# Thought stage rebuilt with fillers behind its means, and sample 0 ahead of sample 1 at the start of the second layer, on eight cores

## The chip, the cores and the metric

The kernel runs on the 8 cores of one Trainium2 chip. Two dies have four cores each. The batch of 16 samples is split over the cores, two samples per core, and the cores exchange nothing. The time of a run is that of its slowest core, in microseconds (us).

## The reference, cut to what matters

Two decoder layers on x (16, 128, 512) and a context of the same shape. Each sublayer's result is added to its input and normalised without a learned scale (eps 1e-5). The parts on which the change touches:

```
# layer 0: latent attention -> x1; cross attention -> x2; thought feed-forward:
x_norm  = layer_norm(x2, in_gamma, in_beta)                  # eps 1e-6
thought = x_norm[:, -1, :] @ agg_w + agg_b                   # last token alone, 512
for _ in range(4):
    t = layer_norm(thought, pn_gamma, pn_beta)
    thought = thought + (gelu(t @ d1_w + d1_b) @ d2_w + d2_b)    # 512 -> 2048 -> 512
gate = sigmoid(x2 @ gate_w + gate_b)                         # every token
out  = layer_norm(x2 + gate * (thought @ bc_w + bc_b), out_gamma, out_beta)
x3   = norm(x2 + out)
# layer 1: attention (16 heads), a recurrence over the tokens, and a feed-forward with
# ternary weights: w / mean|w| of its row, rounded, clipped to -1, 0, 1
```

## The kernel before, in words

Each core runs four blocks of code, one after another. A barrier of all engines lies between two blocks, so a block ends with the last instruction of its slowest engine, and a transfer of the next block is issued only behind it. All orders are written out by hand; the engines meet through semaphores. In the profile PE is TensorE, DVE is VectorE, ACT is ScalarE, POOL is GpSimd and SP issues the transfers.

**Cross attention** (lines 500 to 823) takes 16 double steps of scores, softmax, transposes and weighted values. Each two of them end a pair of heads whose output projection is added to `x2`. Behind the last one of a sample (`last_add`) VectorE takes the moments (L768, L770), GpSimd the reciprocal deviation (`reciprocal_deviation`: a small TENSOR_SCALAR on L89 and a power on L91), and VectorE normalises (L774).

**Thought** (lines 832 to 1321) works on the last token of both samples, kept by feature, as columns of small tiles. TensorE first turns `x2` into `xT` (L1045, kept in the space of `x1`). A first norm follows: a mean by a product with `mean_of` (L1049), `xc`, its square, the variance (L1052), GpSimd's power, three small operations of VectorE to `tT`, then the square matrix `agg` (`square`, L1009). ScalarE copies each half of the product to `parts` (`keep_parts`, L1131), with the sums of its rows. Four steps follow, l = 1 to 4, and each does this:

- `sum_parts` (L1001) adds the four partial rows of the product and turns them back by feature; `picked` (L1237) and `means` (L1065) give the mean of the new thought from the row sums,
- `centre` on VectorE: `th`, `mu`, `xc`, `sq`, `tT`; TensorE's product for the variance (L1070),
- the up projection, 64 instructions (L1080), in two halves; ScalarE copies them to `h` (L1158), TensorE turns them (L1089),
- VectorE multiplies by the deviation and adds the bias (`z`, L1274), ScalarE takes Gelu (L1161), and the down projection follows, 64 instructions (L1101).

Beside that chain each step makes a quarter of layer 1's ternary weights. Two buffers take rows of `w1` and `w2` by transfer (`rows`, L950 and L953). ScalarE sums their absolute values: `sum1` (L1141), four instructions, and `sum2` (L1147). VectorE takes scales and rounds, w1 in `round1` (L1186, ahead of the activations) and w2 in `round2` (L1190, at the step's end); GpSimd narrows each to bf16 (`narrow`, L985); TensorE transposes in groups of eight (`turn_ternary`, L1039) and VectorE clips them into place (`keep_ternary`, L1199 and L1203). ScalarE has this order at the start: `sum1(0)`, then `keep_parts(0)`. TensorE's transposes of w2 stand between the turned halves and the down projection, those of w1 behind the down projection. The gate product of every token (`gate`, L1024, 16 pieces in all, each two instructions) fills gaps of TensorE in the first norm and in steps one and two; VectorE adds the gate's bias (`gated`, L1214). At the end the square matrix `bc` gives one row for each sample, spread over the tokens (L1121), and VectorE writes it to `half` with its bias (L1321).

**The second layer** (lines 1350 to 1889) writes each sample's program as a generator that yields names of parts; `take_turns` merges the two by the list `ORDER`, on every engine. Its first parts: ScalarE's tanh of the gate (L1609), GpSimd's `x2 + ob` (L1696), VectorE's gated sum (L1747), `+ x2` (L1749), moments (L1729, L1731), `centred` (L1754), `x2sum` (L1757), moments again, `x3` (L1762). GpSimd then adds `bo` to x3 (L1703). TensorE turns x3 (L1475) and makes queries and keys (L1491). Before the change both samples go through each part in turn: mix 0, mix 1, mixed_norm 0, mixed_norm 1, norm3 0, norm3 1.

## Time and profile before

| | |
|---|---|
| runs | 468.93, 488.41, 467.28 us; median 468.93 |
| profiled execution | 470.1 us, of which the slowest core (core 3) spans 468.1 |
| spans of the eight cores | 462.7 to 468.1 us, mean granted clock 0.909 to 0.913 |
| busy, slowest core | TensorE 383.4 us (82%), VectorE 252.2 (54%), ScalarE 184.8 (39%), GpSimd 98.6 (21%) |
| thought stage | from 254.7 to 329.4 us of the span |
| second layer up to its query products | from 329.4 to 345.8 us |

A busy share tells little here: in the thought stage each engine waits for another every microsecond. A timeline row has the start in the span and the duration, both in us, the engine, the line, the operation and its operands, and in brackets how long the engine was idle before it and what ended that. A row with x64 stands for 64 instructions in a row, with the time from the first to the end of the last.

### The profile page before, as it was taken

The numbers are of one execution on the slowest core, as the hardware profiler recorded it, in microseconds if no ns is written. First come the engines' busy times: TensorE is split into PE (matmuls) and PEld (weight loads), VectorE is DVE, ScalarE is ACT, GpSimd is POOL, SyncE is SP. The second block draws the span as 40 slices with busy tenths as digits, with TensorE's granted clock in tenths as the row PEclk, the third lists the DMA queues.
The fourth block names the chain that finished last, engine by engine and source line by source line (L and its number), as shares of the span: only waits on it lengthen the run. The fifth ranks groups of instructions, "written<-read, shape, count | busy, mean of one in ns | idle before, by whom it ended". The sixth has DMA issues, their size and how long they took to land. (4 is left out here: it accounts for less than half of the span.)

```text
span 468.1 us, 6701 instructions; the slowest of 8 cores (462.7 to 468.1 us)
## 1 busy us (share of the span) xinstructions
PE 383.4 (82%) x2428; PEld 238.1 (51%) x2428; DVE 252.2 (54%) x557; ACT 184.8 (39%) x500; POOL 98.6 (21%) x176
## 2 busy tenths in 40 slices
PE   5989999998799999999975899998269797256554
PEld 5667767764244444445342666665159473254122
DVE  0135343433486675667541247764834743899763
ACT  2324322230276555656541463531221830902361
POOL 1101211111044424243421043331540001010001
PEclk9899999999899999999998799988759887578788
DMA  7997000000599500000000993500560000000001
GB/s 191 251 291 270 2 1 0 0 1 1 170 306 321 218 1 1 0 1 0 1 1 6 302 304 93 189 30 28 188 216 1 1 1 0 0 2 0 0 1 45
DMA packets 9463, 40.21 MB, mean 86 GB/s; under 512 B 1988, under 2 KB 3160, under 8 KB 6872
## 3 DMA queue, kind: packets, MB, share of 16 engines
q1 hardware_dynamic: 8600, 39.63, 27.2%
q8 instruction: 20, 0.33, 0.3%
q10 hardware_dynamic: 832, 0.17, 0.2%
q14 instruction: 11, 0.09, 0.1%
HBM read 39.26 MB, written 0.53 MB: 85 GB/s over the span
## 5 line engine op out<-in xcount | busy, mean ns | idle before, releaser
L817 POOL TENSOR_SCALAR px<-px,xinv 128x512 f32<-128x512 f32 x64 | 43.1, 691 | 75.4 <-DVE xinv L738 75.4
L683 ACT ACTIVATE px<-xs,xmax 128x512 f32<-128x512 f32 x64 | 43.7, 687 | 32.0 <-DVE xmax L733 32.0
L733 DVE TENSOR_REDUCE xmax<-xs 128x1 f32<-128x512 f32 x64 | 41.0, 683 | 26.9 <-PE xs L625 26.9
L633 PEld LDWEIGHTS xt<-identf,px 128*128 128x128 f32 x256 | 28.5, 141 | 21.4 <-issue 19.4
L633 PE MATMUL xt<-identf,px 128*128 128x128 f32 x256 | 34.2, 275 | 3.8 <-ACT pT L677 3.4
L625 PE MATMUL xs<-kx,qx 64*128 64x512 f32 x128 | 31.8, 615 | 0.7 <-ACT qx L693 0.7
L648 PE MATMUL xo<-pT,vx 128*64 128x512 f32 x128 | 30.8, 604 | 0.9 <-DVE x L763 0.9
L397 ACT ACTIVATE pa<-pa,amax 128x128 f32<-128x128 f32 x32 | 12.4, 390 | 45.9 <-DVE amax L466 45.9
L300 PE MATMUL y<-wo,oaT 128*128 128x512 f32 x64 | 29.0, 596 | 0.8 <-DVE oaT L474 0.8
L89 POOL TENSOR_SCALAR rstd<-moments 128x1 f32<-128x1 f32 x10 | 3.6, 364 | 117.5 <-DVE moments L1731 117.5
L493 POOL TENSOR_SCALAR pa<-pa,ainv 128x128 f32<-128x128 f32 x32 | 11.3, 372 | 74.9 <-DVE ainv L470 74.9
L743 DVE COPY pT<-xt 128x512 f32<-128x512 f32 x32 | 22.1, 690 | 8.8 <-PE xt L633 8.2
L625 PEld LDWEIGHTS xs<-kx,qx 64*128 64x128 f32 x128 | 11.0, 186 | 19.9 <-issue 19.0
L677 ACT ACTIVATE pT<-xt 128x512 f32<-128x512 f32 x32 | 19.1, 596 | 3.6 <-PE xt L633 3.6
L985 POOL TENSOR_SCALAR wb<-w_rows 128x2048 bf16<-128x2048 f32 x8 | 15.2, 1897 | 18.1 <-DVE w_rows L1186 9.8
L474 DVE COPY oaT<-ot 128x512 f32<-128x512 f32 x8 | 5.5, 691 | 23.6 <-PE ot L288 23.6
L1621 ACT ACTIVATE p_h<-p_h,pmax 128x128 f32<-128x128 f32 x32 | 12.3, 387 | 14.6 <-DVE pmax L1776 14.6
L300 PEld LDWEIGHTS y<-wo,oaT 128*128 128x128 f32 x64 | 11.5, 190 | 12.6 <-issue 11.5
L1080 PE MATMUL up<-d,tT 128*32 128x256 f32 x256 | 16.3, 412 | 0.0
L648 PEld LDWEIGHTS xo<-pT,vx 128*64 128x64 f32 x128 | 8.0, 136 | 15.9 <-issue 15.6
L419 DVE COPY kT<-pr 128x512 f32<-128x512 f32 x8 | 5.5, 691 | 18.3 <-PE pr L245 18.3
L240 PE MATMUL pr<-latT,wq 96*128 96x256 f32 x64 | 14.5, 380 | 0.4 <-issue 0.4
(319 smaller groups left out, 798.2 us busy)
## 6 DMA issues: line engine op xcount, KB each, us to landing
d<-dram_d_in SPq DMA_DIRECT2D x2, 4096.0 KB, 28.9
w_rows<-dram_w_in SPq DMA_DIRECT2D x8, 1024.0 KB, 6.3
wo<-dram_wo_in SPq DMA_DIRECT2D x1, 3072.0 KB, 27.4
wo<-dram_wo_in SPq DMA_DIRECT2D x2, 1024.0 KB, 16.7
rows<-dram_rows_in SPq DMA_DIRECT2D x1, 1280.0 KB, 25.9
early_square<-dram_agg_in SPq DMA_DIRECT2D x1, 1024.0 KB, 7.0
gate<-dram_gate_in SPq DMA_DIRECT2D x1, 1024.0 KB, 21.8
early_square<-dram_bc_in SPq DMA_DIRECT2D x1, 1024.0 KB, 11.2
```

The source lines that it names most:

```text
L240: mm = pe.matmul(bank.t[:, j * B * T:(j + 1) * B * T], wq[:, c, n:n + DN], latT[:, c].rearrange("p b t -> p (b t)"), start=(c == 0), stop= ...
L300: mm = pe.matmul(y[b].t[:], oaT[:, b, h, :], wo[:, h, :], start=(h == 0), stop=(h == H0 - 1))
L625: pe.matmul(bank.t[:], q[own(e), u % 2, i * 128:(i + 1) * 128], k[own(e), u % 2, :], start=True, stop=True)\
L633: mm = pe.transpose(xt[e].t[:, m * 128:(m + 1) * 128], px[:, t % 4, e, m * 128:(m + 1) * 128], ident[:])
L648: mm = pe.matmul(xo.t[own(e), :], v[:, b, m, n:n + DX], pT[:, u % 2, e, m, :], start=(m == 0), stop=(m == 3))
L677: act.activation(pT[:, u % 2, 0, :, i * 128:(i + 1) * 128], xt[0].t[:].rearrange("p (m q) -> p m q", m=4), ACT.Copy)\
L683: act.activation(px[:, t % 4, e, :], bank.t[:], ACT.Exp, bias=xmax[:, t % 4, e:e + 1], accum_out=xsum[:, t % 4, e:e + 1]).then_inc(bank.dr ...
L733: dve.tensor_reduce(xmax[:, t % 4, e:e + 1], bank.t[:], X, ALU.max, negate=True).then_inc(x_max[e], 1)
L743: dve.tensor_copy(pT[:, u % 2, 1, :, i * 128:(i + 1) * 128], xt[1].t[:].rearrange("p (m q) -> p m q", m=4))\
L817: pool.tensor_scalar(tile, tile, xinv[:, t % 4, e:e + 1], 1.0, ALU.mult, ALU.mult).then_inc(x_norm[e], 1)
L985: pool.tensor_scalar(out[:], rows[k % 2][:], -MAGIC, 1.0, ALU.add, ALU.mult).then_inc(low, 1)
L1080: mm = pe.matmul(up[i][n * PAD:(n + 1) * PAD, 0:HALF], tT[:, c, :], d1[:, c, n * D + i * HALF:n * D + (i + 1) * HALF], start=(c == 0), sto ...
```

## The change

It has four parts.

1. **Cross attention.** GpSimd takes a second deviation of each sample behind the first (four more operations) and with it a column that picks the last token, normed twice (`second_deviation`). TensorE turns sample 0 of `x2` and multiplies it by that column ahead of the last output projection (`first_sample`), and makes the whole gate product of sample 0 behind it (`first_gate`), in a PSUM bank that the thought stage takes over (`gate_bank`).
2. **Start of thought.** The first norm's mean, variance and power are gone; VectorE multiplies and adds the learned vectors (`first_norm`). ScalarE's Gelu table is loaded ahead. Only sample 1 is turned. The constants for the means move off the small values (`fixed`, `centred_base`), so that the mean of each step is taken off in one operation.
3. **Steps and end.** The sums come half by half, each as soon as its part is there; the transposes of w1 (in step one, two gate pieces) stand behind the means and ahead of the up projection; the variance product stands between the two halves of the up projection. VectorE has `spare(l)` at the end of each step: bias of the gate and tables in step one, `(tanh + 1) * bias + x2` for a sample in steps two and three, `x2 + ob` of both in step four. ScalarE takes tanh in steps two and three. At the end VectorE finishes `half` in two operations for each sample, and ScalarE copies the last two groups of w2 with Sign.
4. **Second layer.** It starts with the moments of `half`; sample 0 goes through `mixed_norm` and `norm3` ahead of sample 1's `mixed_norm`; GpSimd's addition of `bo` waits for the last maximum of the scores.

The core of the diff:

```diff
+            def first_gate():
+                turned, free = xs[0][1], xs[1][1]
+                pe.wait_ge(second_in, 3 * 16)
+                pe.wait_ge(turned.drained, turned.read(0, "x2T"))
+                pe.wait_ge(free.drained, free.read(0, f"s{STEPS - 1}"))
+                for i in range(2):
+                    for c in range(NC):
+                        pe.matmul(gate_bank[:, i * 256:(i + 1) * 256], x1[:, 0, c * 128:(c + 1) * 128],
+                                  W["gate"][:, c, i * 256:(i + 1) * 256], start=(c == 0), stop=(c == NC - 1))
...
+            def second_deviation(b):
+                root, column = rs[:, b:b + 1], again[:, b:b + 1]
...
+                pool.tensor_scalar(column, st[:, b, 7:8], root, root, ALU.mult, ALU.mult).then_inc(*n2_rstd.did("variance"))
+                pool.tensor_scalar(column, column, 1e-6, 1.0, ALU.add, ALU.mult).then_inc(*n2_rstd.did("eps2"))
+                pool.tensor_tensor(column, column, power[:, 0:1], ALU.pow).then_inc(*n2_rstd.did("rstd2"))
+                pool.tensor_scalar(last["column"][:, b:b + 1], ident[:, T - 1:T], column, 1.0, ALU.mult, ALU.mult)\
...
-            for b in range(B):
-                act.wait_ge(x2_turned, b + 1)
-                act.activation(xT[:, b, :], up[b][:], ACT.Copy).then_inc(x2_kept, 1)
+            act.activation(unused[:], ident[:, 0:1], ACT.Gelu)
+            act.wait_ge(x2_turned, 1)
+            act.activation(xT[:, 1, :], up1[:], ACT.Copy).then_inc(x2_kept, 1)
             sum1(0, range(4))
             keep_parts(0)
             for l in range(1, K_STEPS + 1):
                 sum2(l - 1)
+                if l in (2, 3):
+                    act.wait_ge(gate_kept, l - 1)
+                    act.activation(W["tg"][:, l - 2, :], W["tg"][:, l - 2, :], ACT.Tanh, scale=0.5).then_inc(gate_done, 1)
...
+            def mix_bias(b):
+                dve.wait_ge(gate_done, b + 1)
+                dve.scalar_tensor_tensor(half[:, b, :], W["tg"][:, b, :], 1.0, bcb[:], ALU.add, ALU.mult).then_inc(mixing, 1)
+                dve.wait_ge(mixing, 2 * b + 1)
+                dve.tensor_tensor(half[:, b, :], half[:, b, :], x2[:, b, :], ALU.add).then_inc(mixing, 1)
+            def spare(l):
+                if l == 1:
+                    gated(1)
...
+                elif l < 4:
+                    mix_bias(l - 2)
+                else:
+                    dve.wait_ge(second_in, 3 * 16)
+                    for b in range(B):
+                        dve.tensor_tensor(xT[:, b, :], x2[:, b, :], W["rows1"][:, 2 * D:3 * D], ALU.add)
...
                 activations(l, 1)
                 keep_ternary(l, "before")
                 round2(k)
+                spare(l)
...
-ORDER = [(part, b) for part in PARTS[:PARTS.index("queries")] for b in range(B)]
+ORDER = [("mix", 0), ("mix", 1), ("mixed", 0), ("mixed_norm", 0), ("mixed", 1), ("norm3", 0), ("mixed_norm", 1), ("norm3", 1)]
```

**TensorE, from the down projection of step two to the up projection of step three.** In the rows `part` is the down projection's output, `turned` on L1001 and L1060 the sums, `stats` the means and the variance. Before:

```order
L1101 MATMUL part<-d,hT 32x256 x15
L1039 MATMUL tw<-identb,wb 128x128 [waits ternary_narrowed,ternary_kept,gate_kept]
L1039 MATMUL turned<-identb,wb 128x128 [waits ternary_narrowed,ternary_kept]
L1111 MATMUL stats<-identf,wscale 5x128 [waits quantise_vector,scale_rows_kept]
L1001 MATMUL turned<-pick,parts 128x2 [waits parts0_ready]
L1001 MATMUL turned<-pick,parts 128x2 [waits parts1_ready]
L1065 MATMUL stats<-picked,mean_of 128x2 [waits thought_vector] x2
L1070 MATMUL stats<-sq,mean_of 128x8 [waits thought_vector]
L1080 MATMUL up<-d,tT 32x256 [waits thought_vector]
```

Now:

```order
L1183 MATMUL part<-d,hT 32x256 x15
L1060 MATMUL turned<-pick,parts 128x2 [waits parts0_ready]
L1076 MATMUL stats<-identf,wscale 5x128 [waits scale_rows_kept,quantise_vector]
L1060 MATMUL turned<-pick,parts 128x2 [waits parts1_ready]
L1067 MATMUL stats<-picked,mean_of 128x2 [waits thought_vector] x2
L1124 MATMUL gate_bank<-identb,wb 128x128 [waits ternary_narrowed,ternary_kept,gate_kept]
L1124 MATMUL turned<-identb,wb 128x128 [waits ternary_narrowed,ternary_kept]
L1163 MATMUL up<-d,tT 32x256 [waits thought_vector]
L1169 MATMUL stats<-sq,mean_of 128x8 [waits thought_vector]
L1163 MATMUL up<-d,tT 32x256 x16
```

The two groups of transposes moved from ahead of the sums to behind the means, and the variance product from ahead of the up projection into its middle.

**VectorE, end of step two and start of step three.** Before:

```order
L1203 TENSOR_SCALAR w2q<-up 128x8x128 [waits ternary_filled]
L1190 TENSOR_SCALAR w_rows<-w_rows,winv 128x2048
L1237 TENSOR_SCALAR picked<-pick,row_sum 128x2 [waits parts0_ready]
L1237 TENSOR_SCALAR picked<-pick,row_sum 128x2 [waits parts1_ready]
L1246 TENSOR_TENSOR thT<-turned,base 128x8 [waits thought_bases,sum_filled]
```

Now:

```order
L1287 TENSOR_SCALAR w2q<-up 128x8x128 [waits ternary_filled]
L1274 TENSOR_SCALAR w_rows<-w_rows,winv 128x2048
L1371 SCALAR_TENSOR_TENSOR half_broadcast<-tg,bcb 128x512 [waits gate_through_tanh]
L1373 TENSOR_TENSOR half_broadcast<-half_broadcast,x 128x512 [waits mix_vector]
L1322 TENSOR_SCALAR picked<-pick,row_sum 128x2 [waits parts0_ready]
L1322 TENSOR_SCALAR picked<-pick,row_sum 128x2 [waits parts1_ready]
L1333 TENSOR_TENSOR shifted<-turned,centred_base 128x8 [waits thought_bases,sum_filled]
```

Two operations on whole tiles of 128x512 stand between the rounding of w2 and the picks.

**ScalarE, start of the thought stage, now.** The name `part` is the first square matrix's output, `w_rows` the rows of w1:

```order
L1226 ACT_TABLE_LOAD
L1226 ACTIVATE unused<-identf 128x1
L1228 ACTIVATE x<-up 128x512 [waits x2_turned]
L1218 ACTIVATE gone,wsum<-w_rows 128x512 [waits w1_rows0_loaded]
L1218 ACTIVATE gone,wsum<-w_rows 128x512 x3
L1208 ACTIVATE parts,row_sum<-part 128x256 [waits part0_filled]
```

The copy of the parts stands behind the four sums, as it did before; the table load is new here.

## Rows read from the trace of the kernel before

**Rows 1.** The page: the span, and TensorE's granted clock in 40 slices.
```profile
span 468.1 us, 6701 instructions; the slowest of 8 cores (462.7 to 468.1 us)
...
PEclk9899999999899999999998799988759887578788
```

**Rows 2.** Timeline of the slowest core, end of the cross attention.
```profile
250.00 1.10 PE L611 MATMUL xo<-oT,wox 128*128 128x512 f32 x2 [0.78 <-ACT oT L701]
...
253.34 0.55 POOL L91 TENSOR_TENSOR rs<-rs,power_x 128x1 f32<-128x1 f32 x1
...
254.74 0.33 SPq L950 DMA_DIRECT2D w_rows<-dram_w_in  x1
```

**Rows 3.** Timeline, start of the thought stage.
```profile
261.55 0.63 ACT L1141 ACTIVATE gone<-w_rows 128x512 bf16<-128x512 f32 x1 [4.19 <-DMA w_rows<-dram_w_in]
...
263.10 1.60 PE L1009 MATMUL part<-early_square,tT 128*32 128x256 f32 x16
...
264.25 0.38 ACT L1131 ACTIVATE parts<-part 128x256 f32<-128x256 f32 x1
...
264.88 1.54 PE L1024 MATMUL tw<-gate,x 128*128 128x256 f32 x6
...
269.16 3.66 PE L1080 MATMUL up<-d,tT 128*32 128x256 f32 x64
```

**Rows 4.** Timeline, the down projection of step one.
```profile
274.99 3.66 PE L1101 MATMUL part<-d,hT 128*32 128x256 f32 x64
```

**Rows 5.** Timeline, from the down projection of step two to that of step three.
```profile
288.83 3.66 PE L1101 MATMUL part<-d,hT 128*32 128x256 f32 x64
...
291.36 1.90 POOL L985 TENSOR_SCALAR wb<-w_rows 128x2048 bf16<-128x2048 f32 x1 [1.27 <-DVE w_rows L1190]
...
292.20 1.20 DVE L1237 TENSOR_SCALAR picked<-pick,row_sum 128x2 f32<-128x2 f32 x2 [1.03 <-ACT parts L1131]
...
293.43 0.95 PE L1001 MATMUL turned<-pick,parts 128*128 128x2 f32 x8
...
295.80 3.66 PE L1080 MATMUL up<-d,tT 128*32 128x256 f32 x64
...
301.23 3.66 PE L1101 MATMUL part<-d,hT 128*32 128x256 f32 x64
```

**Rows 6.** One line each (L1237, L1747): durations in ns, shortest, median, longest.
```profile
L1237 DVE TENSOR_SCALAR picked<-pick,row_sum x8: 217/228/1081, 267.2 to 305.5; 128x2 f32<-128x2 f32 x8
...
L1747 DVE SCALAR_TENSOR_TENSOR residual<-tg,half_broadcast x2: 656/1830/3005, 330.1 to 334.8; 128x512 f32<-128x512 f32 x2
```

**Rows 7.** Timeline, step four and the end of the thought stage.
```profile
308.20 5.35 PE L1080 MATMUL up<-d,tT 128*32 128x256 f32 x64
...
315.31 3.66 PE L1101 MATMUL part<-d,hT 128*32 128x256 f32 x64
...
324.02 1.86 PE L1009 MATMUL part<-early_square,tT 128*32 128x256 f32 x16
...
327.66 1.47 DVE L1321 SCALAR_TENSOR_TENSOR half_broadcast<-bcb,up 128x512 f32<-128x512 f32 x2 [2.84 <-PE up L1121]
```

**Rows 8.** Timeline, the second layer's first transfer and its query products.
```profile
329.37 0.81 SPq L1459 DMA_DIRECT2D pT_hq<-dram_ctx_in  x2
...
345.76 5.56 PE L1491 MATMUL bank<-x3T_uk,wq 128*128 128x128 f32 x32
```

**Rows 9.** Stretches of 1 us: busy time of each engine, granted clock third from the end.
```profile
254.00:255.00 1.00, 0.20 (x1) 0.24 (x2) 0.47 (x1) 0.00 (x0) 0.24 (x3) 0.50 0.00 0
...
264.00:265.00 1.00, 1.00 (x15) 0.52 (x8) 0.00 (x0) 0.80 (x5) 0.00 (x0) 0.88 1.03 352
...
310.00:311.00 1.00, 1.00 (x16) 0.58 (x12) 0.90 (x5) 0.00 (x0) 0.00 (x0) 0.50 0.01 3
...
348.00:349.00 1.00, 1.00 (x7) 1.00 (x7) 0.00 (x0) 0.00 (x0) 0.00 (x0) 0.50 0.00 0
```

**Rows 10.** Transfers by line: size, median us from issue to landing.
```profile
wq<-dram_wq_in SPq DMA_DIRECT2D x1, 1024.0 KB, 8.1
```

352 lines of the change are left out of this document (197 added, 155 removed).

## The prediction

> **What bounds the kernel now.** The page comes first [rows 1]: the slowest core spans 468.1 us, and the profiled execution took 470.1, so 2.0 us lie around the span. The tenths show a TensorE busy most of the time, but with a granted clock below 0.9 in slices 22, 23 and 27 to 30, in the thought stage and at the start of the second layer (and later in that layer, which the change leaves alone). No engine is the bound there. What sets the time is a chain of small steps, so I read the timeline of that stretch in order of time, and ask of each matmul group what it waited for.
>
> At the end of the cross attention the last projection of TensorE starts at 250.00 and the block ends at the first transfer issue of the next one, 254.74 [rows 2]. Call that issue T. In the thought stage ScalarE's first sum over weight rows starts at 261.55, T+6.81, and it waited for the DMA issued at T [rows 3]. The four sums come ahead of ScalarE's copy of the first part, which starts at 264.25, T+9.51. TensorE's first matrix was ready for it soon after 263.10. The up projection of step one starts at 269.16, the down projection at 274.99 [rows 3, 4]. In the middle of a step [rows 5] the reader is to see the gap between the end of one down projection (288.83 + 3.66 = 292.49) and the start of the next up projection (295.80): 3.3 us of transposes, sums and means, and 5.43 us from there to the next down projection. Down end to down start is 8.74 us for step three. It is 10.17 us for step two (gate pieces stood in its path) and 10.42 us for step four, whose up projection took 5.35 us instead of 3.66 because the granted clock was 0.50 in it, the lower level of 1.2 GHz [rows 7, 9]. The second layer starts at 329.37 and its first query matmul at 345.76, 16.39 us later [rows 8]; all of it is VectorE working through four norms, one operation of which took 3.0 us.
>
> **The change, part by part.** Sums are against the profiled execution.
>
> *End of cross attention.* TensorE does four transposes and eight small instructions (four products, two passes each) ahead of the last projection. Eight such instructions take 0.95 us [rows 5], four transposes about half of that; 0.8 us of it falls into TensorE's wait for ScalarE. The projection starts 0.7 us later, so does all behind it. Then there are two new tails. GpSimd has four operations behind its last power: one power at 0.55 us and three smaller ones with their waits, 1.5 us behind 253.9 + 0.7, which is 256.1. TensorE has eight gate products, 16 instructions; six take 1.54 us at full clock [rows 3], so 4.1 us from 251.7, which is 255.8. They end together: **+1.5 us** (bounds +0.7, if only the projection counts, and +3, if the clock falls in the gate products).
>
> *Start of the thought stage.* The mean, variance and GpSimd power of the first norm go, and TensorE can have the first product done some 4 us after T instead of 10. This gives nothing. ScalarE's order still has the four sums over weight rows ahead of the copy of the parts, and they wait for a transfer that cannot be issued before T. The copy stays at T+9.5. What is gained is what lay behind it: the gate pieces that kept TensorE until 266.4, and one VectorE operation of the mean. Sums at once, means, centre, scale, with two gate pieces as filler, put the up projection at T+12.7 instead of T+14.4. But TensorE has nothing between T+4.2 and T+9.9, nearly 6 us. In the trace its clock fell 3 to 4 us after it went idle behind the 1.10 us at 250.00, and was at 0.50 until about 264 [rows 9]. So I take the low clock here, which roughly doubles the small products (T+14.1) and a quarter of the up projection. The variance product now stands in its middle (0.3), and five gate pieces stand between the transposes and the down projection; together with four transposes that is 3.1 us against 2.2 before. The down projection of step one starts at T+21.7 instead of T+20.25: **+1.5 us** (bounds -0.6 at full clock, +2.5 at low clock throughout). The table load moved ahead of the stage hides behind the transfer and would show only if the gate pieces were shorter.
>
> *Step two.* Without gate pieces, and with half of the sums ahead of the second part's copy, the up projection follows the down end by 2.5 us: 0.6 to the second part, 0.5 for its sum, 0.45 for the issue of the means, 0.9 for 16 transposes. The transposes are 0.3 us longer than what they are to fill. From up start to down start it was 5.43; the variance product adds 0.3, and VectorE, whose variance, scales and rounding now come behind that product, some 0.15. 8.4 instead of 10.17: **-1.8 us** (down to -0.1, if the clock falls).
>
> *Steps three and four.* The same arithmetic gives 8.4 against 8.74. Against it stands what VectorE does ahead of them. A product and a sum of 128x512, both from two SBUF operands, follow the rounding of w2, 1.4 us alone. At that very moment GpSimd starts its narrowing of 1.90 us [rows 5]. The first pick waited for such a narrowing in this trace: 1081 ns instead of 228 [rows 6], from 292.20 to the narrowing's end at 293.26. The other row of group 6 is a VectorE operation of the new kind: 3005 ns beside two GpSimd sums, 656 ns without them. So one of the two operations runs, GpSimd takes its turn, the other waits: 0.7 + 1.9 + 0.7 = 3.3 us behind a rounding that ends 2.3 us after the down start. The picks come at 6.0, where the means could have started at 4.8. Down to down 9.6: **+0.85 us each** (bounds -0.35 and +0.85). For step four I keep the low clock that it had, since the gap ahead of it gets longer rather than shorter. The Trainium skill (SBUF — State Buffer, Who interferes with whom) says that GpSimd and a VectorE instruction with two SBUF inputs exclude each other for the whole instruction and that the issue order decides. By it these two terms stand as written; if only one-input forms were held up, as in the pick's row, each would be 1.2 us smaller.
>
> *End of the stage.* From the last down end (315.31 + 3.66) it was 10.4 us to the next block: the last matrix waited for two groups of transposes and started at 324.02, and VectorE wrote the broadcast from 327.66 on [rows 7]. Now the matrix starts 1.3 us after the down end, the rows are read 3.7 us later as before, and VectorE has four operations of 0.8 us instead of two; ScalarE's two sign copies end about there. 1.3 + 7.2 + 0.3 = 8.8: **-1.6 us** (bounds -2.2 and -0.3, if the last two sums in SBUF hold VectorE as well).
>
> *Second layer.* Tanh, the gated sum with its 3.0 us, the addition and GpSimd's sums go from its start. VectorE's path to the query products is now: two statistics (1.0 each), a product and a sum (0.75 each), statistics, GpSimd's power (1.5 with its waits), 0.5, then for sample 1 the sum, statistics, power and 0.5 again; 10.4 us to the second transposes, 11.2 us to the query products instead of 16.4: **-5.2 us**. Those were half at low clock (32 in 5.56 us, [rows 8, 9]); TensorE now has shorter idle stretches ahead of them, for which I take **-0.6 us** (bounds 0 and -2). GpSimd's sums, now behind the scores, meet VectorE operations with one SBUF operand; 0, and +1.3 if they don't pass each other. The weights stay out of the way: wq landed 8.1 us after its issue [rows 10], some 9 us into the layer.
>
> Sum: +1.5 +1.5 -1.8 +0.85 +0.85 -1.6 -5.2 -0.6 = -4.5 us, so 465.6 for an execution like the profiled one. That one stands 1.2 us above the median of 468.93, which gives **464.4 us**.
>
> **Rivals.**
> 1. *VectorE and GpSimd don't hold each other up* in the new work of steps two to three: two terms lose 1.2 us each, 462.0. For it: they may start in another order; against it: [rows 6]. Chance 0.15.
> 2. *The clock stays at 2.4 GHz*: the fillers stand where TensorE was idle. The start gives -0.6 instead of +1.5, and step four's up projection loses its 1.6 us: 460.7; with rival 1 as well 458.3. Against it: no filler stands in the 6 us wait of the start. Chance 0.15.
> 3. *The first norm's removal counts in full*, because the transfer lands earlier or the parts get past the sums: 5 us more, 459.4. Against it: the order on ScalarE. Chance 0.05.
> 4. *The low clock in every up projection*, slower than before: the gap between down and up consists of tiny products and transposes, and it gets longer in front of steps three and four. Before, one of the three lost 1.7 us. If all three do, +3.4, another +1.0 at the start and no gain in the queries +0.6: -4.5 + 5.0 = +0.5, so 469.4. It decides from the third low up projection on. Chance 0.05.
> 5. *The second layer is held by its weights*: if wq landed 2 us later than before, 466.4. Chance 0.05.
>
> **How the numbers follow.** The forecast has 0.55. Its own bounds reach about 2.5 us both ways. The range of 8 in 10 takes in rivals 1, 5 and most of 2 and leaves out the far ends: 459.0 to 468.5. A change counts from 2%, which is 9.4 us: 459.5 and 478.3. Below 459.5 lie rival 3, a third of rival 2 and a tail, 0.12. Above 478.3 lies nothing that I can price, 0.02. Within 2%: 0.86.
>
> **What would show it.** ScalarE's copy of the first parts should still start 9.5 us after the stage's first transfer issue, with TensorE idle ahead of it and then at a clock of 0.50. Between the rounding of w2 and the picks of steps three and four one of VectorE's two new operations should last over 1.5 us. Down end to down start should be 8.4, 9.6 and 9.6 (plus 1.7 where the clock is low). The query products should start 11 us into the layer. The forecast is wrong if the copy of the parts comes early, if the picks aren't late, or if more than one of the three later up projections is slow.

## The result, and the profile after

The kernel before had 468.71 us (median of 467.28 to 488.41, four runs), the changed one 465.6 us (462.45 to 481.87, four runs). One of the four executions of each kernel here took some 15 to 20 us more on part of the cores, as a few of e5 to e7 and nearly all of e9 to e12 did, those of the kernel before among them, and the ratios leave such executions out where there are others. The ratio is 0.9891, with a 95% interval of 0.9847 to 0.9935: 1.1% less, some 5.1 us, not the 2% that count as a change here. The forecast was 464.4 us, from 459.0 to 468.5, and no change; the execution profiled took 462.45. The time came out near the forecast, but in the mean of the eight cores the change gained 7.0 us where the terms of the forecast make 4.5.

The page of the changed kernel, its slowest core (core 7): the span, and TensorE's granted clock in 40 slices.

```profile
span 460.4 us, 6740 instructions; the slowest of 8 cores (455.3 to 460.4 us)
...
PEclk9999999999799999999999669999769887578788
```

Against [rows 1], slices 23 and 24 are lower than any there in this stage: on this core most of the start of the thought stage runs at half clock. Which core is the slowest hangs on where its clock falls, so I read all eight. T is the stage's first transfer issue, B the second layer's, Q its first query product. Each number is a mean over the eight cores of starts in the timeline; then come the mean of the eight spans, and how many of the 24 up projections of steps two to four took longer than 4.5 us (3.7 before the change, 4.1 after it at full clock, since the product for the variance stands inside).

```
                    T      T to    down start to down start   step 4's   B to Q   Q to   mean    slow
                           down 1  1 to 2   2 to 3   3 to 4   down to B           end    span    ups
before              252.7  20.4    13.8     12.4     14.1     14.0       16.4     121.1  464.8    8
the change          253.9  21.9    12.0     13.9     13.4     11.7       10.9     120.0  457.8   10
e1 parts first      255.3  16.3    14.5     13.9     13.6     11.7       10.9     119.9  456.1   14
e2 narrow late      254.9  21.7    12.0     12.0     12.0     11.8       10.9     121.3  456.6    0
e3 old order        255.3  22.0    12.0     14.1     14.1     11.7        9.9     119.3  458.4   14
e4 busy start       254.8  20.2    12.0     14.3     13.4     11.7       10.8     119.2  456.4   12
e5 bcb first        254.6  16.0    12.7     12.0     12.0     11.7       10.9     118.5  448.5    1
e6 queries first    254.5  21.8    12.0     14.1     13.4     11.7        9.6     121.9  459.0   11
e7 no tail          253.7  22.0    12.0     13.5     13.5     11.7       10.9     120.9  458.1    8
e8 turn first       254.1  21.8    12.3     12.3     12.3     11.7       10.9     119.4  454.8    0
```

From before to the change the mean span falls by 7.0 us: +1.2 (T), +1.5, -1.8, +1.5, -0.7, -2.2, -5.5 and -1.1. The slowest core's span falls from 468.1 to 460.4 here, but this is the fastest of the change's executions. Over all of them the time falls less, and what the traces show that fits it is that the change spreads the cores: B - T was 74.2 to 74.9 us on all, and is 70.9 to 72.3 on five and 75.2 to 75.7 on three (cores 1, 3 and 5). In the execution of 467.09 us one core spans 465.1 us and the others 454.3 to 459.1.

The places of the forecast in the timeline of core 7. The end of the cross attention:

```profile
248.89 1.10 PE L622 MATMUL xo<-oT,wox 128*128 128x512 f32 x2
249.83 3.62 PE L685 MATMUL gate_bank<-gate,x 128*128 128x256 f32 x16
...
252.83 0.55 DVE L816 TENSOR_SCALAR x<-x,st,rs 128x512 f32<-128x512 f32 x1 [1.01 <-POOL rs L98]
252.91 0.60 POOL L858 TENSOR_SCALAR again<-st,rs 128x1 f32<-128x1 f32 x1
...
254.52 0.27 POOL L864 TENSOR_SCALAR last_token<-identf,again 128x1 f32<-128x1 f32 x1
...
255.08 0.33 SPq L1012 DMA_DIRECT2D w_rows<-dram_w_in  x1
```

From the last projection to T it was 4.74 us [rows 2] and is 6.19. TensorE's products end at 253.45, GpSimd's tail at 254.79, and T follows GpSimd. The start of the stage:

```profile
261.99 0.63 ACT L1218 ACTIVATE gone<-w_rows 128x512 bf16<-128x512 f32 x1 [4.71 <-DMA w_rows<-dram_w_in]
...
264.45 0.36 ACT L1208 ACTIVATE parts<-part 128x256 f32<-128x256 f32 x1
...
265.05 1.84 PE L1060 MATMUL turned<-pick,parts 128*128 128x2 f32 x8 [4.71 <-ACT parts L1208]
...
269.59 3.64 PE L1163 MATMUL up<-d,tT 128*32 128x256 f32 x32
...
273.69 1.93 PE L1163 MATMUL up<-d,tT 128*32 128x256 f32 x32
...
278.31 3.66 PE L1183 MATMUL part<-d,hT 128*32 128x256 f32 x64
```

The copy of the parts starts at T + 9.4, as in [rows 3] (T + 9.5), although the product that it copies is over some 6 us earlier. On the eight cores it starts at T + 7.8 to T + 9.8, as the rows of w1 land. TensorE waits 4.71 us for it, takes 1.84 us for what takes 0.95 at full clock, and half of the up projection takes 3.64 us instead of 1.93. The same in stretches of 2 us (of each engine the busy time; the granted clock is the third number from the end):

```profile
258.00:260.00 2.00, 2.00 (x12) 0.93 (x4) 0.53 (x3) 0.00 (x0) 0.00 (x0) 0.50 1.05 393
264.00:266.00 2.00, 0.95 (x5) 0.98 (x5) 0.36 (x2) 2.00 (x7) 0.00 (x0) 0.50 0.96 279
270.00:272.00 2.00, 2.00 (x24) 0.99 (x20) 0.00 (x0) 0.00 (x0) 0.00 (x0) 0.50 0.98 365
276.00:278.00 2.00, 2.00 (x12) 1.71 (x11) 1.93 (x8) 1.02 (x5) 1.54 (x1) 1.00 0.00 0
```

The clock is at 0.50 in the first of these rows, while TensorE is still busy: its long wait begins only at 260.3. Read in short stretches, it falls within 2 us of T on seven of the eight cores, behind a stop of 1.68 us at the block's border that core 6, where it doesn't fall, has as well. On cores 1, 2 and 7 it then stays at 0.50 through the long wait. On cores 0, 3, 4 and 5 it is back at 1.00 at T + 4.5, half a microsecond ahead of the wait, and falls again some 2.7 us into it; on core 6 it falls there for the first time. Core 0, in its wait:

```profile
258.50:259.50 1.00, 0.00 (x0) 0.00 (x0) 0.00 (x0) 0.67 (x3) 0.00 (x0) 1.00 0.95 287
```

From the down projection of step two to the next, the place of [rows 5]:

```profile
290.34 3.66 PE L1183 MATMUL part<-d,hT 128*32 128x256 f32 x64
291.20 1.35 DVE L1274 TENSOR_SCALAR w_rows<-w_rows,winv 128x2048 f32<-128x2048 f32 x1
292.48 0.67 DVE L1371 SCALAR_TENSOR_TENSOR half_broadcast<-tg,bcb 128x512 f32<-128x512 f32 x1
292.75 2.16 POOL L1047 TENSOR_SCALAR wb<-w_rows 128x2048 bf16<-128x2048 f32 x1 [1.27 <-DVE w_rows L1274]
293.18 2.26 DVE L1373 TENSOR_TENSOR half_broadcast<-half_broadcast,x 128x512 f32<-128x512 f32 x1
295.37 0.35 DVE L1322 TENSOR_SCALAR picked<-pick,row_sum 128x2 f32<-128x2 f32 x2
295.64 0.61 PE L1067 MATMUL stats<-picked,mean_of 128*128 128x2 f32 x4 [0.44 <-DVE picked L1322]
...
297.09 1.93 PE L1163 MATMUL up<-d,tT 128*32 128x256 f32 x32
```

VectorE's product takes 0.67 us and its sum, which starts beside GpSimd's narrowing, 2.26; it ends 0.53 us behind the narrowing. The picks stand behind it and TensorE's means wait for them. The end of the stage and the start of the second layer:

```profile
315.61 3.66 PE L1183 MATMUL part<-d,hT 128*32 128x256 f32 x64
...
320.84 1.07 PE L1094 MATMUL part<-early_square,tT 128*32 128x256 f32 x16 [0.47 <-DVE tT L1417]
...
326.06 0.69 DVE L1426 TENSOR_TENSOR half_broadcast<-tg,half_broadcast 128x512 f32<-128x512 f32 x1
...
327.35 0.81 SPq L1563 DMA_DIRECT2D pT_hq<-dram_ctx_in  x2
...
333.38 0.55 DVE L1856 TENSOR_SCALAR residual<-residual,moments,rstd 128x512 f32<-128x512 f32 x1 [0.70 <-POOL rstd L98]
333.84 0.75 DVE L1851 SCALAR_TENSOR_TENSOR residual<-residual,rstd,x 128x512 f32<-128x512 f32 x1
...
336.69 0.55 DVE L1856 TENSOR_SCALAR residual<-residual,moments,rstd 128x512 f32<-128x512 f32 x1 [1.05 <-POOL rstd L98]
337.30 1.12 PE L1579 MATMUL bank<-identf,residual 128*128 128x128 f32 x4 [0.95 <-DVE residual L1856]
338.20 5.51 PE L1595 MATMUL bank<-x3T_uk,wq 128*128 128x128 f32 x32
```

The last matrix starts 1.6 us after the down projection's end; 8.1 us lie between that end and B, where it was 10.4 [rows 7]. VectorE's last two sums in SBUF, ahead of the vector that the matrix waits for, take 2.97 us together (L1390 from 317.74) beside a narrowing of 2.16. The query products come 10.85 us into the layer instead of 16.39 [rows 8], and still at half clock.

### The profile page after: what moved, and what is told of

It is laid out like the page before. It is cut to its first block and busy times, and to the rows that moved or that the text cites. A ratio compares the mean times of both kernels' runs of the same rounds, so it can differ in the third digit from the quotient of the medians.

```text
span 460.4 us, 6740 instructions; the slowest of 8 cores (455.3 to 460.4 us)
## 1 busy us (share of the span) xinstructions
PE 384.7 (84%) x2440; PEld 239.1 (52%) x2440; DVE 253.7 (55%) x557; ACT 186.5 (41%) x503; POOL 98.2 (21%) x180
## 5 line engine op out<-in xcount | busy, mean ns | idle before, releaser
L775 DVE TENSOR_REDUCE xmax<-xs 128x1 f32<-128x512 f32 x48 | 30.2, 685 | 26.9 <-PE xs L636 26.9
L722 ACT ACTIVATE px<-xs,xmax 128x512 f32<-128x512 f32 x48 | 32.7, 685 | 27.6 <-DVE xmax L775 27.6
L659 PE MATMUL xo<-pT,vx 128*64 128x512 f32 x128 | 30.8, 604 | 0.9 <-DVE x L805 0.9
L500 POOL TENSOR_SCALAR pa<-pa,ainv 128x128 f32<-128x128 f32 x32 | 11.3, 372 | 74.9 <-DVE ainv L477 74.9
L636 PEld LDWEIGHTS xs<-kx,qx 64*128 64x128 f32 x96 | 10.8, 185 | 20.1 <-issue 19.2
L1722 ACT ACTIVATE p_h<-p_h,pmax 128x128 f32<-128x128 f32 x32 | 12.3, 386 | 14.6 <-DVE pmax L1870 14.6
L1047 POOL TENSOR_SCALAR wb<-w_rows 128x2048 bf16<-128x2048 f32 x8 | 16.0, 1996 | 10.4 <-DVE w_rows L1270 5.3
L307 PEld LDWEIGHTS y<-wo,oaT 128*128 128x128 f32 x64 | 11.5, 190 | 12.6 <-issue 11.5
L659 PEld LDWEIGHTS xo<-pT,vx 128*64 128x64 f32 x128 | 8.1, 136 | 15.9 <-issue 15.6
L636 PE MATMUL gate_bank<-kx,qx 64*128 64x512 f32 x32 | 16.3, 589 | 0.0
```

The source lines that it names most:

```text
L307: mm = pe.matmul(y[b].t[:], oaT[:, b, h, :], wo[:, h, :], start=(h == 0), stop=(h == H0 - 1))
L636: pe.matmul(bank.t[:], q[own(e), u % 2, i * 128:(i + 1) * 128], k[own(e), u % 2, :], start=True, stop=True)\
L659: mm = pe.matmul(xo.t[own(e), :], v[:, b, m, n:n + DX], pT[:, u % 2, e, m, :], start=(m == 0), stop=(m == 3))
L722: act.activation(px[:, t % 4, e, :], bank.t[:], ACT.Exp, bias=xmax[:, t % 4, e:e + 1], accum_out=xsum[:, t % 4, e:e + 1]).then_inc(bank.dr ...
L775: dve.tensor_reduce(xmax[:, t % 4, e:e + 1], bank.t[:], X, ALU.max, negate=True).then_inc(x_max[e], 1)
L1047: pool.tensor_scalar(out[:], rows[k % 2][:], -MAGIC, 1.0, ALU.add, ALU.mult).then_inc(low, 1)
```

## The experiments

Every kernel is the changed one with the edit shown. Kernels e1 to e4 ran on one chip (before: median 469.51), e5 to e8 on another (470.59).

**e1, the parts ahead of the sums.**

```
-            sum1(0, range(4))
             keep_parts(0)
+            sum1(0, range(4))
```

> The changed kernel with one edit: ScalarE copies the two parts of the first thought product to SBUF ahead of its four sums over weight rows, not behind them. All times from T, the stage's first transfer issue, on each core. Theory A (the order on ScalarE binds the start): the copy starts at T+2 to T+3 instead of T+9.4, the sums, means and centred rows of step one are done by T+6, and what is next is the weights: the four sums (0.6 us each, from T+6.9), the first weight's rounding and its transposes. The up projection starts at T+11 to T+12.5 instead of T+12.9 to T+15, the down projection of step one at T+18 to T+20.5 instead of T+20.6 to T+23.2, and the kernel takes 2 to 4 us less than the change. Theory B (the transfer of the weight rows binds, and the parts only stood in its shadow): up and down projection stay within 0.7 us of where they are, and the time too. Theory C (TensorE, having done its small products early, is idle for longer ahead of the up projection, and its clock is low in it on all cores): the up projection starts earlier, but lasts 5.5 us or more everywhere; the down projection gains less than 1.5 us.

Measured: 461.37 us, ratio to before 0.9815 (0.9758 to 0.9871). Core 0:

```profile
257.05 0.38 ACT L1208 ACTIVATE parts<-part 128x256 f32<-128x256 f32 x1 [0.24 <-PE part L1094]
...
260.06 0.63 ACT L1218 ACTIVATE gone<-w_rows 128x512 bf16<-128x512 f32 x1 [2.10 <-DMA w_rows<-dram_w_in]
...
268.08 3.66 PE L1183 MATMUL part<-d,hT 128*32 128x256 f32 x64
...
276.71 0.43 DVE L1383 TENSOR_SCALAR bcb<-bcb 128x512 f32<-128x512 f32 x1 [3.97 <-DMA bcb<-dram_bcb_in]
277.18 0.36 DVE L1322 TENSOR_SCALAR picked<-pick,row_sum 128x2 f32<-128x2 f32 x2
```

The copy starts 2.4 us after T (254.60 here; up to 3.6 us on the others) and the down projection of step one 5.6 us earlier in the mean, so the order on ScalarE was the bound (A). Theory A had the up projection at T + 11 to T + 12.5; it starts at T + 5.8 to T + 10.1, since it needs no rounded weights at all. But only 2.9 us of the 5.6 reach B. Step two's up projection is slow on three cores, and on six cores VectorE's halving of `bcb` waits 0.7 to 4.0 us for the last of the transfers in line, with step two's picks behind it.

**e2, the second narrowing late.** In GpSimd's loop over the steps:

```
+                if l > 2:
+                    pool.wait_ge(kept.sem, kept.at(l - 1, "th"))
+                    narrow(l - 2, 1)
                 reciprocal_deviation(...)
                 narrow(l - 1, 0)
-                narrow(l - 1, 1)
+                if l in (1, K_STEPS):
+                    narrow(l - 1, 1)
```

> The changed kernel with one edit: in steps two and three GpSimd's second narrowing of rounded weights (128x512, 2.2 us beside VectorE) is put off until the hidden rows of the next step are in, so that it doesn't stand beside VectorE's product and sum of 128x512. Theory A (the two engines hold each other up, as the prediction says): VectorE's operation of 2.26 us beside the narrowing falls to about 0.7 us, and from down end to down start steps three and four take 8.4 us instead of 9.0, 0.6 us each on every core, 1.2 us in all. Theory B (the 2.26 us are hidden, another chain sets the means): VectorE's operation gets short, but down end to down start stays at 8.9 to 9.0. Theory C (the narrowing is moved onto the path: the down projection waits for w2's half): 0.5 to 2 us longer per step.

Measured: 462.45 us, ratio 0.9855 (0.9781 to 0.993). Core 0:

```profile
291.51 0.67 DVE L1375 SCALAR_TENSOR_TENSOR half_broadcast<-tg,bcb 128x512 f32<-128x512 f32 x1
292.21 0.69 DVE L1377 TENSOR_TENSOR half_broadcast<-half_broadcast,x 128x512 f32<-128x512 f32 x1
292.82 0.22 DVE L1326 TENSOR_SCALAR picked<-pick,row_sum 128x2 f32<-128x2 f32 x1
293.61 0.23 DVE L1326 TENSOR_SCALAR picked<-pick,row_sum 128x2 f32<-128x2 f32 x1 [0.56 <-ACT parts L1212]
...
295.53 1.90 POOL L1047 TENSOR_SCALAR wb<-w_rows 128x2048 bf16<-128x2048 f32 x1 [5.02 <-DVE thT L1350]
```

The sum falls from 2.26 to 0.69 us and the second pick now waits for ScalarE's copy instead. Down start to down start is 12.0 us three times on every core, where the change took 12.6 from step two to three and from three to four at full clock: the 0.6 us of theory A, which makes down end to down start 8.4 us, the forecast's figure without the mutual hold. What no theory had: none of the 24 later up projections is at low clock, against 10 in the change. B - T is 3.4 us shorter in the mean, of which 1.2 us is the hold and some 2.0 the clock. Only 1.2 us of it are left in the mean span: in this execution T is 1.0 us later than in the change's and the time from Q to the end 1.3 us longer, both in stretches that the edit doesn't touch.

**e3, the old order of the norms.** In `ORDER`, `("mixed_norm", 1)` ahead of `("norm3", 0)` again.

> The changed kernel with the order of the second layer's first norms put back: VectorE does the mixed norm of sample 1 ahead of the third norm of sample 0, as before the change. Theory A (the layer's front is VectorE's chain, and most of the 5.5 us gained there is work that went from it to the thought stage): the query products start 0 to 1 us later than the 10.9 to 11.1 us into the layer of the change, since both orders hold the same operations; of the 5.5 us gained, 4.5 or more are the moved tanh, gated sum and sums. Theory B (sample 0 ahead of sample 1 is itself what gains, because GpSimd's powers and the transposes hide behind the other sample): the query products start 1.5 to 3 us later, at 12.5 to 14 us into the layer. Everything ahead of the layer is the same.

Measured: 464.82 us, ratio 0.9892 (0.9836 to 0.9948), the change's own. Both theories missed the sign: the query products start 9.8 us into the layer on seven cores, 1.0 us *sooner*. VectorE's last operation ahead of them in this kernel, core 4, B at 326.12:

```profile
333.21 0.52 DVE L1856 TENSOR_SCALAR residual<-residual,moments,rstd 128x512 f32<-128x512 f32 x1
...
334.43 0.55 DVE L1856 TENSOR_SCALAR residual<-residual,moments,rstd 128x512 f32<-128x512 f32 x1 [0.71 <-POOL rstd L98]
```

It ends 8.9 us into the layer, against 9.9 in the change. There VectorE waits for a power of GpSimd twice, 0.70 us ahead of sample 0's third norm and 1.05 ahead of sample 1's; here the first power is hidden behind sample 1's mixed norm and one wait of 0.71 is left. So of the 5.5 us gained at the layer's front, the rest of the change made 6.5, and the order gives 1.0 back. That rest is above all the work moved out of the layer; GpSimd's addition of `bo`, put behind the scores, was not tried apart.

**e4, TensorE busy at the start.** 22 transposes to a bank that nothing reads, behind `gate(1)`.

> The changed kernel with 22 transposes of 128x128 that nothing reads put into TensorE's wait at the start of the thought stage, behind the gate pieces and ahead of the first means. Their result is used by nobody. Theory A (low clock, as predicted: TensorE is idle for some 6 us and runs the first up projection at 0.50 for it): with the gap half filled the clock stays at 1.00, the first up projection takes 4.1 us instead of 4.5 to 6.0, the transposes ahead of it and the gate pieces behind take half, and the down projection of step one starts at T+19 to T+20.5 on all cores. Theory B (the clock falls for another reason, or the length of the gap doesn't matter): the first up projection is low on most cores as before, and the down projection stays at T+20.6 to T+23.2, or is later by what the fillers stand in the way, up to 1 us.

Measured: 462.45 us in one run. Core 0:

```profile
256.93 2.56 PE L1141 MATMUL turned<-identf 128*128 128x128 f32 x22
261.84 1.02 PE L1060 MATMUL turned<-pick,parts 128*128 128x2 f32 x8 [2.35 <-ACT parts L1210]
...
264.58 3.20 PE L1165 MATMUL up<-d,tT 128*32 128x256 f32 x32
```

Theory A is half right. The transposes of the parts take 1.02 us instead of 1.84 (on seven cores, 1.46 on one) and the down projection starts 1.7 us earlier in the mean, where TensorE is idle for 0.9 to 3.2 us before them instead of 3.4 to 5.4. But the up projection is still slow on seven of eight cores (4.8 to 5.8 us): the fall came later, not never. The early fall, within 2 us of T, is there on five cores (1, 3, 4, 5 and 6), ahead of the fillers, so the long wait does not cause that one.

**e5, bcb first.** e1 and e2 together, and on SP:

```
             rows(1)
+            sp.dma_start(bcb[:], ...)
             sp.wait_ge(part_full[1], 1)
             sp.dma_start(square_w[:], dram["bc"])
-            sp.dma_start(bcb[:], ...)
```

> The changed kernel with three edits: the parts copied ahead of ScalarE's sums, GpSimd's second narrowing of steps two and three put off (each measured alone before), and the 0.25 MB transfer of the bias rows (bcb) issued ahead of the 1 MB transfer of bc instead of behind it. In the trace of the first of these, VectorE's halving of bcb in step one waited 3.97 us for that transfer (L1383 at 276.71, core 0) and held up the picks of step two behind it, so that the down projection of step one, 3 to 7 us earlier, gave only 3 us. Theory A (the queue on VectorE behind the wait for bcb is the next bound): that wait falls below 1.5 us, step two's up projection starts at T+20.5 to T+23 on all cores instead of T+23.2 to T+25.5, the thought stage lasts 66.5 to 69 us, and the kernel 457 to 460 us. Theory B (the weights of step two, still in transfer, bind): the wait goes, but step two's up or down projection waits for something else and starts within 0.7 us of where it was; stage 68.5 to 70.5 us, kernel 459.5 to 462 us. In steps three and four no up projection is at low clock, and down to down is 12.05 us, as with the narrowing put off alone.

Measured: 456.45 us (453.86 to 457.77 in the three that the ratio takes), ratio 0.97 (0.9624 to 0.9775). The wait for `bcb` is gone on seven cores; on core 4 it is 1.4 us, and its up projection of step two is the one slow one. Step two's up projection starts at T + 20.1 to T + 24.6 and the stage takes 61.8 to 66.2 us, on every core less than theory A had. Part of that is theory A's own sum: at full clock 41.7 us lie between that start and B, so its starts, T + 20.5 to T + 23, make 62.2 to 64.7 and not 66.5 to 69. This version beats both kernels: its interval lies below the change's.

**e6, the queries of sample 0 first.** TensorE alone gets its own order at the layer's start: `mixed_norm`, `norm3` and `queries` of sample 0, then `mixed_norm` and `norm3` of sample 1, then as before.

> The changed kernel with one edit: TensorE alone has another order at the start of the second layer, in which the query products of sample 0 stand ahead of the transposes of sample 1's context and third norm; all other engines keep the change's order. Theory A (in the change sample 0 is early on VectorE only; TensorE's order still has its products behind sample 1's transposes, so that 10.85 us is when sample 1 is ready): the first query product starts 8.5 to 9.5 us into the layer instead of 10.85, when its weights (issued 0.9 us into the layer, some 8 us in transfer) and sample 0's transposes are there, and the kernel takes 0.8 to 2 us less. Theory B (the weights bind at 10.8 us anyway): no change. Theory C (the query products start sooner, but the keys and scores, or ScalarE's table load and copies, end where they did): first product earlier by 1.5 us, time from it to the end longer by as much.

Measured: 466.26 us, ratio 0.9933 (0.9903 to 0.9964). Cores 6 and 0, the first query products (start of the layer 324.9 and 330.4):

```profile
333.39 5.45 PE L1599 MATMUL bank<-x3T_uk,wq 128*128 128x128 f32 x32 [0.75 <-ACT x3T_uk L1709]
```

```profile
341.87 5.22 PE L1599 MATMUL bank<-x3T_uk,wq 128*128 128x128 f32 x32 [3.06 <-issue]
```

Four cores start at 8.4 to 8.9 us, as theory A had it; the other four at 10.2 to 11.5 us, with no releaser in core 0's row. The transfer table gives one: `wq` landed 7.5 us after its issue on core 6 and 10.6 on core 0, and 0.9 + 10.6 = 11.5 is when core 0 starts. That sum comes within 0.3 us of Q on every core, so even the early four have little left before the weights bind. On the other half they do, and the run gains nothing. The time from Q to the end is 1.9 us longer than in the change, as theory C would have it, but it ranges from 118.5 to 121.3 us between kernels that are alike there, so C is not shown. In the changed kernel the same transfer takes up to 10.2 us (core 1), whose query products start at 11.1 instead of 10.85.

**e7, no tail.** Three of GpSimd's four added operations left out at the end of the cross attention (its output is not the kernel's).

> The changed kernel without three of GpSimd's four added operations at the end of the cross attention (the second variance, its epsilon and its power); the column uses the first reciprocal deviation instead, so the output differs. TensorE's added gate products stay. T minus the start of the last weight group of the block was 9.2 us before the change and 11.1 after. Theory A (GpSimd's tail sets T, TensorE's products end 1.3 us earlier beside it): T comes 1.1 to 1.5 us earlier, at 9.6 to 10.0 us, where TensorE's gate products bind, and the GpSimd operation that took 0.60 us beside VectorE's normalisation is gone. Theory B (the gate products set T): T stays within 0.3 us. Theory C (all of the 1.9 us is the tail): 1.9 us earlier.

Measured: 463.41 us in one run, too few to set beside the change's 462.45 to 467.09; the gain is read from the stretch alone. Core 2:

```profile
247.89 3.62 PE L685 MATMUL gate_bank<-gate,x 128*128 128x256 f32 x16
...
250.96 0.53 POOL L858 TENSOR_SCALAR last_token<-identf,rs 128x1 f32<-128x1 f32 x1
...
251.78 0.33 SPq L1006 DMA_DIRECT2D w_rows<-dram_w_in  x1
```

From the gate products to T it is 3.9 us instead of 5.25 on every core: 1.3 us less, theory A; now TensorE and GpSimd end together (251.51 and 251.49). One point of A failed: a small GpSimd operation is long here too, 0.53 us in the place of the 0.60. The same operation took 0.27 us in the change, where nothing of VectorE ran beside it; here it stands beside VectorE's normalisation.

**e8, the transposes first.** `turn_ternary(l - 1, "behind")` ahead of the sums again in steps two to four.

> The changed kernel with one part undone: in steps two to four the 16 transposes of w1's rounded weights (0.9 to 1.1 us) stand again ahead of the sums and means on TensorE, not behind the means as fillers. Theory A (fillers behind the means are worth their length, since VectorE's centred rows take 0.5 us or more to come and the parts are not there for the first 0.9 us either): down end to down start gets 0 to 0.4 us longer, because ahead of the sums TensorE waits for ScalarE's copy and VectorE's picks anyhow. Theory B (their place costs their whole length): 0.8 to 1.1 us longer per step, 2.5 to 3.3 us in all. Theory C (a TensorE without its long wait ahead of the means keeps its clock): all up projections of steps two to four at 4.1 us, and B minus T down by up to 2 us.

Measured: 461.82 us in one run. Core 1:

```profile
286.52 3.66 PE L1183 MATMUL part<-d,hT 128*32 128x256 f32 x64
290.12 0.62 PE L1124 MATMUL gate_bank<-identb,wb 128*128 128x128 bf16 x8
...
291.91 0.59 PE L1067 MATMUL stats<-picked,mean_of 128*128 128x2 f32 x4
292.95 1.93 PE L1163 MATMUL up<-d,tT 128*32 128x256 f32 x32 [0.46 <-DVE tT L1338]
```

Down start to down start is 12.3 us three times on all eight cores, and no up projection is slow. Against 12.0 (to step two) and 12.6 (to steps three and four, full clock) the fillers behind the means are worth 0.3 us once and cost 0.3 us twice: there the picks come late anyhow, and the transposes can stand in that wait. B - T is 2.5 us shorter than in the change, most of it the clock, as theory C had it.

**e9 to e12, all four edits, and fillers at the layer's start.** e9 and e11 are e5 with the old order of e3; e10 adds 48 unread transposes at the start of the second layer on TensorE; e12 is e5 again.

> The kernel of the run before with the bias rows issued first (parts ahead of the sums, second narrowing put off, bcb ahead of bc; 456.45 us), and with the second layer's first norms in the order from before the change (mixed norm of sample 1 ahead of the third norm of sample 0). Theory A (the gains stand in different stretches and add up): the stage as there, 61.8 to 66.2 us; the query products 9.8 us into the layer instead of 10.85; 455 to 456 us, 3.0 to 3.4% under the kernel before the change. Theory B (the products of both samples follow one another on TensorE, and what waits for them is sample 1): the query products come 1 us sooner, the kernel's end stays, 456 to 457.5 us.

> The kernel of the run before this one (four edits) with 48 transposes of 128x128 that nothing reads at the very start of the second layer on TensorE, in its wait for sample 0's context and third norm. Theory A (the low clock in the first query products, 5.0 to 5.8 us instead of 3.7, comes from TensorE's idle stretch at the start of the layer, which no step of the change shortens): the first query products take 3.7 to 4.2 us on most cores, and all behind them comes 1 to 1.8 us sooner; 1 to 1.5 us less than the run before this one. Theory B (the clock falls later in the layer instead, or the wait for the norms behind the fillers is long enough by itself): the query products stay at 5 us or more, or another stretch of that layer turns low; time within 0.7 us. Theory C (the fillers stand in the way of the context's transposes): the query products start later than 9.8 us into the layer.

> The kernel with all four edits once more, beside the three-edit one on the same chip, since in its first run the stretch ahead of the thought stage was 20 us longer on most cores and its time can't be set beside the others. Theory A (gains add up): 455 to 456 us and 0.5 to 1.7 us less than the three-edit kernel of the same chip. Theory B: the query products are 1 us sooner, the time the same within 0.5 us.

> The three-edit kernel again (parts ahead of the sums, second narrowing put off, bcb ahead of bc), as the yardstick for the one before it: 456 to 457 us, 2.6 to 3.3% under the kernel before the change, query products 10.85 us into the layer on all cores. If it is above 459 us, its first result was a lucky draw of where the clock falls late in the second layer.

Measured, on two more chips: e9 0.9751 (0.971 to 0.9792) and e10 0.9716 (0.9675 to 0.9758) of before, intervals that overlap. Of e11 and e12 one execution each can be compared, 455.94 and 455.91 us, beside 470.17 and 470.7 of before. Of cores 0 to 5 of e11, three have their first query product at 9.8 us and three at 10.7 to 11.3, so on half of them something takes the order's 1.0 us back; that it is the weights, as in e6, was not followed up. The times of e11 and e12 do not tell theory A from B. In e10 they come at 9.4 us on four cores and at 10.0 to 12.1 on the others, and three of the first four (cores 0, 3 and 5) still take 5.36 us, although on core 0 TensorE waited only 1.30 and 0.60 us behind fillers and transposes. Over all eight cores the first query products take 4.6 us in the mean, as against 4.7 in e9. Theory B holds.

## Why the prediction came out as it did

- *End of cross attention*, +1.5: T is 1.2 us later in the mean, but T moves between executions: 253.9 to 255.3 us in kernels that are alike up to T. Inside one execution, from the block's last 16 products with values (L648 before, L659 now) to T, it is 9.18 us before and 11.07 after, on every core: +1.9, within the bounds. The last projection starts 0.45 us later and not 0.7, and GpSimd's tail behind its power takes 2.0 us and not 1.5. The way was wrong in one point: the two tails do not end together. TensorE's took 3.62 us, not 4.1, and GpSimd's alone sets T, by 1.3 us (e7).
- *Start of the stage*, +1.5: 21.9 - 20.4 = +1.5. The order on ScalarE, the idle TensorE and the low clock are all in the rows; e1 shows the first on its own, e4 that a shorter wait puts the low clock off. Two steps were not as written, so the exact hit is in part luck. The removed norm does give something where the rows of w1 land early: with the first sum at T + 5.2 to T + 5.6 the copy started at T + 8.3 to T + 9.5 before (cores 0, 5 and 6) and starts at T + 7.8 to T + 8.0 now (0, 2, 4 and 6); the forecast took one core, whose rows came late. And the clock falls ahead of the long wait on seven cores. On cores 1, 2 and 7 it is low from then on, so there the wait is not what made it fall; on the other five it does fall in the wait, as forecast. The price of the order was larger than the first norm's 5 us of rival 3: 5.6 us at the down projection.
- *Step two*, -1.8: 13.8 to 12.0, as worked out.
- *Steps three and four*, +0.85 each: this is where the step missed. The mutual hold is there, but the sum takes turns with the narrowing alone: the picks start 5.0 us behind the down start, where I had 6.0, so down end to down start is 9.0, not 9.6. The hold was priced at 1.2 us each and costs 0.6 (e2); against 8.74 before that makes +0.25 each. The rest is the clock. I kept it low in step four and full in step three; it fell in step three on six cores and in step four on four. That makes +1.5 and -0.7 in the mean: on balance +0.8 instead of +1.7.
- *End of the stage*, -1.6: -2.2. Down end to B is 8.1 us, not 8.8: 1.6 to the last matrix, not 1.3, as its vector waits behind the two held sums, and 6.5 from there, not 7.5, as VectorE's four operations start 3.2 us behind the matrix and take 2.7, where 3.7 and 3.2 were written.
- *Second layer*, -5.2: -5.5, near. But it is 6.5 less 1.0 (e3), so two misses offset each other, and I hadn't seen that the new order makes VectorE wait for a second power.
- *The clock of the query products*, -0.6: they still take 5.2 us in the mean (3.8 to 5.8), 0.5 less than the 5.65 of before. From Q to the end it is 1.1 less, which is within the 118.5 to 121.3 us of the kernels that are alike there, and so not shown to be the change's.
- *The rivals.* No mutual hold (1): false, 2.26 against 0.69 us, though its price of 1.2 us a step was twice the 0.6 measured. Full clock (2): false at the start, true of step four on four of eight cores. First norm in full (3): false, the copy is at T + 7.8 to T + 9.8. Low clock in every up projection (4): it is the state of cores 1, 3 and 5 in all but step two, and there B - T is 0.3 to 1.0 us *longer* than before. They span 458.8 to 459.1 us where cores 0, 2 and 4 span 455.3 to 456.3. I had given it 0.05 as if all cores fell alike. By the forecast's own sign, more than one of the three later up projections slow, it is wrong on these three cores. Weights (5): 0.3 and 0.2 us on cores 1 and 5; e6 shows them right behind.
- *The Trainium skill* (SBUF — State Buffer, Who interferes with whom) has the two engines exclude each other for a whole instruction with two SBUF inputs. e2 agrees: 2.26 us beside a narrowing of 2.16, 0.69 without it.
- *The sum.* From -4.5 the forecast came to 464.4 us, and 465.6 was measured. The mean of the eight spans fell by 7.0 us, 2.5 more than forecast: 0.9 in steps three and four, 0.6 at the end of the stage, 0.3 in the second layer, 0.5 behind Q and some 0.3 in T. The time fell by less, some 5.1 us, as it goes by the slowest core and the cores now lie apart, which no term had. That the time is so near is luck.

What stays open: which feature of a step makes the clock fall. e2 (12.0 us a step) and e8 (12.3) have no slow up projection, the change (12.6) has 10 of 24, and TensorE's wait between the down and the up projection is alike in the change (0.44 us, for the picks) and in e8 (0.46, for the centred rows). In the kernel before, steps three and four have the same 3.3 us between down and up projection with the same waits, and the clock is low in step four on every core and in step three on none. That both edits cure it is shown; why is not. For the late narrowing it is more than one draw: in steps three and four none of the 96 up projections of e2, e5 and e9 to e12 is slow, and 8 to 14 of 16 are in each of the change, e1, e3, e4, e6 and e7. e8 was profiled once.

## What to carry to other kernels

When a chain is shortened, ask which engine's program order still holds its next link: here a copy of 0.4 us stood behind sums that waited for a transfer, and only with two lines of ScalarE swapped did the removed norm pay (5.6 us at the first down projection, 2.9 at the next block); and the wait that surfaces next (a small load issued last, with the picks queued behind it) is found in the same way. Keep GpSimd's long copies away from VectorE's sums of two SBUF tiles that stand ahead of a critical small operation. Judge such a change by stage and by core, since clock falls spread the cores (455.3 to 460.4 us in the profiled execution). Anchor a stretch inside one execution, since T alone moves by over 1 us between executions.

## What I had not expected of the hardware

- The granted clock can be the larger part of a gain. The same 64 instructions (with the product for the variance between them) take 4.1 or up to 6.0 us, and an edit of 0.3 to 0.6 us per step took the slow ones from 10 of 24 to none (e2, e8), which was 2.0 of the 3.4 us that e2 gained in the stage.
- The clock can fall while TensorE is busy: within 2 us of T on seven cores of the change, behind a stop of 1.68 us, and not on core 6 behind the same stop.
- Filling half of TensorE's wait delayed the fall but did not avert it (e4: 4.8 to 5.8 us on seven cores with 0.9 to 3.2 us still idle).
- One transfer of 1 MB, issued at the same point of the program, lands after 7.3 to 10.6 us depending on the core (e6), which decides whether a reorder of 2 us is worth anything.
